# Linear attention: the inverted denominators in four PSUM banks, divided in two steps

**Profile.** How to read it: one execution, slowest core, us unless ns; L and a number is a source line. 1 busy time by engine, 2 the same in 40 slices (tenths; PEclk the granted TensorE clock), 3 DMA queues, 4 the chain that set the end, 5 groups by cost and what they waited for, 6 DMA issues and landing times. The chain is left out here.

```text
span 624.7 us, 11690 instructions
## 1 busy us (share of the span) xinstructions
PE 549.4 (88%) x4038; PEld 477.0 (76%) x4038; DVE 409.6 (66%) x1042; ACT 279.0 (45%) x590; POOL 228.2 (37%) x342
## 2 busy tenths in 40 slices
PE   5899948799999999999999867588897999999973
PEld 4799837787888889898989654366785999988862
DVE  2498975868788886888788877745584423322166
ACT  1543334544646464564645434645310555545310
POOL 2367781502121211212112112862013777777400
PEclk9999967999999998999999997699998999999988
DMA  7312113000000000000000520502001333333277
GB/s 229 90 51 68 34 52 101 1 1 3 1 1 2 1 2 1 2 1 2 1 3 1 163 91 12 165 27 77 1 2 42 98 106 103 106 106 101 86 224 214
DMA packets 27444, 37.03 MB, mean 59 GB/s; under 512 B 4541, under 2 KB 22782, under 8 KB 27390
## 3 DMA queue, kind: packets, MB, share of 16 engines
q1 hardware_dynamic: 23166, 24.78, 12.9%
q0 software_dynamic: 4224, 11.54, 5.9%
HBM read 25.95 MB, written 10.35 MB: 58 GB/s over the span
## 5 line engine op out<-in xcount | busy, mean ns | idle before, releaser
L2749 DVE TENSOR_TENSOR w1raw<-ps,w1raw 128x192 f32<-128x192 f32 x43 | 15.4, 357 | 69.1 <-ACT w1raw L2529 69.1
L670 PE MATMUL ps<-b_x_hi,wa_hi 128*128 128x288 f32 x192 | 57.7, 301 | 0.5 <-PEq L104 0.5
L1643 POOL TENSOR_TENSOR c_rstd<-c_ve,mhalf 128x2 f32<-128x2 f32 (+2 forms) x20 | 13.5, 674 | 121.8 <-DVE c_ve L564 121.8
L671 PE MATMUL ps<-b_x_lo,wa_hi 128*128 128x288 f32 x192 | 57.3, 298 | 0.0
L672 PE MATMUL ps<-b_x_hi,wa_lo 128*128 128x288 f32 x192 | 57.0, 297 | 0.0
L2818 POOL DMA_INDIRECT kv<-x_rows,r_src_i x43 | 41.8, 971 | 27.2 <-issue 10.7
L1710 POOL TENSOR_TENSOR w1raw<-w1raw 128x288 f32<-128x288 f32 x16 | 16.6, 1054 | 80.5 <-DVE w1raw L1400 80.5
L2342 PE MATMUL ps<-w,w1raw 96*128 x172 | 44.6, 381 | 1.3 <-ACT w1raw L2541 1.3
L1394 DVE TENSOR_TENSOR w1raw<-ps,decay 128x960 f32<-128x960 f32 x32 | 36.9, 1152 | 6.0 <-PE ps L1039 5.1
L670 PEld LDWEIGHTS ps<-b_x_hi,wa_hi 128*128 128x128 f32 x192 | 36.6, 191 | 1.3 <-issue 0.9
L1262 ACT ACTIVATE c_xn<-hres,c_shift,c_rstd 128x256 f32<-128x256 f32 x18 | 9.9, 594 | 60.6 <-POOL c_shift L1652 60.6
(11 more groups left out here) (393 smaller groups left out, 1634.5 us busy)
## 6 DMA issues: line engine op xcount, KB each, us to landing
d_x<-y_rows SPq DMA_DIRECT2D x18, 256.0 KB, 3.9
w1raw<-in_W_t SPq DMA_DIRECT2D x8, 384.0 KB, 6.4
x_rows<-w1raw SPq DMA_DIRECT2D x6, 384.0 KB, 2.5
a_xt<-in_x_t SPq DMA_DIRECT2D x8, 256.0 KB, 3.6
a_xfl<-in_x_flat SPq DMA_DIRECT2D x8, 256.0 KB, 2.7
out<-hres SPq DMA_DIRECT2D x16, 128.0 KB, 3.5
w<-in_W_t SPq DMA_DIRECT2D x8, 192.0 KB, 4.7
w1raw<-in_Ws_t SPq DMA_DIRECT2D x1, 768.0 KB, 9.4
```

Of the source, the lines that this page charges most:

```text
L670: nc.tensor.matmul(out, x_hi, w_hi, start=start, stop=False)
L671: nc.tensor.matmul(out, x_hi, w_lo, start=False, stop=False)
```

**Starting point.**

| | us |
|---|---|
| time, median of 3 runs | 631.09 (630.64 to 634.8) |
| time of the profiled execution | 626.41 |
| span of the profiled execution | 624.7 |
| TensorE matmul busy | 549.4 (88%) |
| VectorE busy | 409.6 (66%) |
| ScalarE busy | 279.0 (45%) |
| GpSimd (POOL) busy | 228.2 (37%) |
| mean granted TensorE clock | 0.958 of full speed |

**Task.**

```
q = phi(x @ W_Q.T);  k = phi(x @ W_K.T);  v = x @ W_V.T        # phi(u) = elu(u) + 1
per row t:  S = gamma * S + outer(k_t, v_t)
            z = gamma * z + k_t
            num = S . q_t
            den = sum(z * q_t) + EPS                           # one number per head and row
gate = sigmoid(x @ W_g.T + b_g)
y = (num / den) * gate;  out = y @ W_O.T
```

**Patch.** Strip 1 gets a bank of its own, as do the others: strips 0, 1, 2, 3 go to banks 4, 2, 5, 3, all four side by side with no wait between them. The division is two instructions of 576 columns: strips 0 and 2 out of banks 4 and 5, then strips 1 and 3 out of banks 2 and 3. scores(b, 1), which writes banks 4 and 5, waits for the first of them only. Because banks 2 and 3 are now written, spread_out waits for `rows_read` in the first batch and for the feed-forward sum of unit b - 2 (`h2_done`), and output_text(3), which writes bank 2, waits for both divisions of batch 4.

```diff
             def spread_out(b):
                 pe.wait_ge(gate_read, 2 * (b + 1))
                 pe.wait_ge(rd_done, b + 1)
+                if b == 0:
+                    pe.wait_ge(rows_read, 2)
+                ge(pe, h2_done, b - 1)
                 for c in range(DP):
-                    for j in (0, 2, 3):
+                    for j in range(NP):
                         rows = slice(QR * j, QR * j + QR)
-                        mm = nc.tensor.matmul(ps[:, (4, None, 5, 7)[j], c * DW:(c + 1) * DW], spread[rows, c, :],
+                        mm = nc.tensor.matmul(ps[:, (4, 2, 5, 3)[j], c * DW:(c + 1) * DW], spread[rows, c, :],
                                               rd[rows, :], start=True, stop=True)
                         if c == DP - 1 and j:
                             mm.then_inc(spread_done, 1)
-                pe.wait_ge(spread_done, 3 * b + 1)
-                for c in range(DP):
-                    first = T + c % 2 * DW
-                    mm = nc.tensor.matmul(ps[:, 4 + c // 2, first:first + DW], spread[QR:2 * QR, c, :], rd[QR:2 * QR, :],
-                                          start=True, stop=True)
-                mm.then_inc(spread_done, 1)
 
             def scores(b, j):
                 if j == 0:
                     pe.wait_ge(phi_done, NP * (b + 1))
                 elif j == 1:
-                    pe.wait_ge(sg_done, 3 * (b + 1))
+                    pe.wait_ge(sg_done, 2 * b + 1)
                 else:
                     pe.wait_ge(masked, NP * b + j - 1)
                 col = 0
@@ -1070,6 +1067,8 @@
 
             def output_text(b):
                 pe.wait_ge(h2_done, b)
+                if b < LAST:
+                    pe.wait_ge(sg_done, 2 * (b + 2))
                 for j in range(NP):
                     mm = split_products(nc, ps[:, 2, 0:D], y_hi_text[:, j, :], y_lo_text[:, j, :],
                                         wo_hi[:, j, :], wo_lo[:, j, :], j == 0, j == NP - 1)
@@ -1421,12 +1420,11 @@
             def divide(b):
                 dve.wait_ge(gate_read, 2 * (b + 1))
                 dve.wait_ge(spread_done, 3 * b + 2)
-                nc.vector.tensor_tensor(sg[:, 3, :], ps[:, 7, 0:T], sg[:, 3, :], ALU.mult).then_inc(sg_done, 1)
-                dve.wait_ge(spread_done, 3 * b + 3)
                 s = sg[:, 0:NP:2, :]
                 nc.vector.tensor_tensor(s, ps[:, 4:6, 0:T], s, ALU.mult).then_inc(sg_done, 1)
-                s = sg[:, 1, :].rearrange("p (h c) -> p h c", h=2)
-                nc.vector.tensor_tensor(s, ps[:, 4:6, T:T + T // 2], s, ALU.mult).then_inc(sg_done, 1)
+                dve.wait_ge(spread_done, 3 * b + 3)
+                s = sg[:, 1:NP:2, :]
+                nc.vector.tensor_tensor(s, ps[:, 2:4, 0:T], s, ALU.mult).then_inc(sg_done, 1)
```

**Predicted.** TensorE's queue was taken to bound the attention loop. Seven batches saving 7.9 us, less 0.9 us in batch 0 and 0.1 us at output_text, gave -6.9 us: 631.09 to 624.2 us, range 620.5 to 628.0.

**Effect.** New time over old: 0.9888, so faster.

The changed kernel takes 625.7 us (median of 4, 622.7 to 625.87), the kernel before 631.49 us beside it; the ratio is 0.9888 (95% interval 0.9849 to 0.9927). Two later pairings give 0.9866 (0.982 to 0.9913, 623.76 against 632.33 us) and 0.9863 (0.9803 to 0.9923). So the change saves 1.1 to 1.4%, 6 to 9 us.

A forecast was written before the change was run, and what follows sets the result against it.

The forecast's parts named there:

- The saving per batch: Spreading on TensorE's queue: 2.20 us becomes 1.07, saving 1.13 us a batch, 7.9 us over seven batches (5.6 to 8.2).
- The third rival: Spreading: four strips run at the engine's rate, 0.33 us more in each of eight batches; 626.8 us, 10 in 100.
- the Trainium skill's 3.07 times: Spreading: the skill's speedup for four row tiles, not 4; by it four strips would take 1.45 us.
- The cover of the division: Batches 1 to 7: the first division ends 0.66 us before TensorE asks for the scores, so it costs nothing.
- The hidden case: Loop: a chain through VectorE, POOL and ScalarE sets the step, only batch 0's loss is left; 632.0 us, 5 in 100.
- the turns: Spreading: all 32 passes run one behind the other, 4.45 us instead of 2.20; +19 us, 650 us, 4 in 100.
- Batch 0: First batch: the spreading waits for ScalarE's copies of bank 3, making the batch 0.9 us longer (0.8 to 1.0).
- The second rival: Batch 0: the clock falls there while the other stretch stays, losing 1.5 us; 625.7 us, 14 in 100.
- output_text: Wait for both divisions ahead of output_text, acting once, at b = 3: costs 0.1 us (0 to 0.2).
- The first rival: Batch 4: the stretch at clock 0.50, which costs 1.5 us, goes away; -8.4 us, 622.7 us, 25 in 100.
- The sign of being wrong: Loop: wrong if batches are not closer, or the clock between 119 and 346 us changes by more than one low-clock stretch.
- The sum: Whole kernel: -7.9 + 0.9 + 0.1 = -6.9 us, from 631.09 to 624.2 us; the forecast keeps 42 in 100.

The follow-up runs named there:

- twice: The changed kernel with every spreading done twice, the second time over the first with the same values; ratio to the kernel before 0.9998.
- after_third: The changed kernel without any edit, traced a third time; 28.92 us between the first two spreadings.
- own_banks_again: The changed kernel with strips 1 and 3 in free banks 6 and 7 in batch 0, no copy wait there, second run; 620.87 us, ratio to before 0.9821.
- wait_only: The kernel before plus one wait: batch 0's spreading waits for the copies of bank 3; 637.91 us, ratio 1.0082.
- before_third: The kernel before without any edit, traced a third time; no time of its own is given under this name.
- own_banks_first: The changed kernel with strips 1 and 3 in free banks 6 and 7 in batch 0, copy wait moved to batch 1; 619.69 us, ratio to before 0.9814.
- busy_first: The changed kernel with six products nobody reads ahead of batch 0's wait; 620.7 us, ratio to before 0.9822.

**Why the prediction was right.**

The time (624.2 us forecast; 625.7, 623.76 and 623.34 us measured) and the sign hold, and the steps that carry them do so one by one.

*The saving per batch.* Forecast 1.13 us; the distances of the spreadings shrink by 30.53 - 29.35 = 1.18, 1.18, 1.20 and 1.21 us where both clocks are full. The queue is held 1.06 us, not 1.07, and the strips run side by side at one strip's speed: 32 passes in 1.13 us. The 0.04 us that the sum misses is not in the queue's hold (2.20 - 1.06 = 1.14); I have not placed it. (A slip in the forecast's working changes nothing: 0.139 us a pass is 1.11/8, where it has 1.12/8.)

*The third rival, and the Trainium skill's 3.07 times.* Four strips give 4 x 1.11/1.13 = 3.9 times here, at 72 columns. The figure of the Trainium skill (TensorE: Matmul & The Clock Gate, Measured speedup vs the span model) is for 512 columns, which no run here shows.

*The cover of the division.* Forecast 0.66 us ahead, measured 0.65 us; both_divisions, which lets the scores wait for the second division and so uses it up, costs 0.06 us a batch.

*The hidden case and the turns.* The distances of twice exclude the first, the 1.13 us the second.

*Batch 0.* Forecast 0.9 us at full clock, 1.0 us in after_third. The second rival, that the clock falls there, came true in all three traces of after, with 33.3 to 34.5 us to batch 1's spreading; it was sized at 1.5 us and cost 2.8 us in the first of them (34.5 against 30.7 + 1.0). But the step that tied the fall to the new wait failed: before falls there as well (32.3, 32.4 us), and own_banks_again falls without the wait. What the wait adds is its 1 us, or, where the drop lasts through it, 2 us against before with a drop (34.5 against 32.4).

*output_text.* Forecast 0.1 us. The timeline of batch 4 after, VectorE and TensorE:

```profile
243.69 0.75 DVE L1427 TENSOR_TENSOR w1raw<-ps,w1raw 128x576 f32<-128x576 f32 x1
...
244.22 0.28 PE L672 MATMUL ps<-b_wo_hi,b_y_lo 128*128 128x256 f32 x1
244.59 0.36 PE L670 MATMUL ps<-b_wo_hi,b_y_hi_text 128*128 128x256 f32 x1
```

0.37 us between two products that stand 0.12 us apart elsewhere: 0.25 us, mis-sized by 0.15. The second division ends at 243.69 + 0.75 = 244.44 there, 0.1 us after output(3, 1) would have gone on, as forecast; what was left out is the further 0.15 us from the end of the division to the start of the product that waited for it. Without clock drops (wait_only against after) the distance of batch 4 to 5 shrinks by 34.14 - 33.27 = 0.87 us and not 1.18; the gap is most of that difference.

*The first rival.* It came true beyond its size: not one stretch of 1.5 us went, but all of the loop's. In before_third they cost 33.56 - 30.55 = 3.0, 1.5 and 1.5 us in batches 1, 2 and 4, against wait_only, which has none. That they went because the spreading is half as long is not shown. For it: own_banks_first, busy_first and after_third, with the short spreading, have none, with a clock in batch 0 (0.87 to 1.00) like that of the three traces of before, which have one to three. Against it: wait_only has the spreading of before and twice one of 2.02 us, and neither has a drop between 150 and 345 us. Both have a long one in batch 0 (0.61 and 0.50), which may be the reason; no run separates the two.

*The sign of being wrong.* The prediction also says that it is wrong if the clock between 119 and 346 us changes by more than one such stretch. That sign was met in the first pair of traces: the 3.4 us of batch 4 went and 10 us in batch 0 came. The time held all the same, since the one gave 1.5 us and the other took 2.8.

*The sum.* At full clock the six distances shrink by 187.65 - 180.80 = 6.85 us (wait_only against after, added up), the stretch from batch 7's spreading to the next block by 0.9 us (50.5 to 49.6, means of three traces), and batch 0 gives back 1.0: 6.75 us, where 6.9 was forecast. The 0.9 us are not at full clock (0.87 to 0.93 before, 0.95 to 0.96 after), so some of them may be clock too. The drops in the loop and in batch 0 come on top. The mean distance sum of the three traces of before is 191.2, so its drops in the loop cost 3.55 us, and after has none. In batch 0 the drops cost before 31.8 - 30.7 = 1.1 us and after 34.1 - 31.7 = 2.4 us, 1.3 more. Together 6.75 + 3.55 - 1.3 = 9.0 us. That this is the difference of the means from L1005 to the next block (273.5 to 264.5) is no test, since the parts are cut from the same traces; the medians of the longest pairing, measured apart from them, differ by 8.6 us. The terms at full clock were right, but for output_text. The clock, which the forecast left as it was, added some 2 us by these traces; three of each kernel are few to say how often each drop falls, and the first pairing's 5.8 us shows how far the draws of the clock, behind the loop too, can hide it. That 625.7 us came so near 624.2 is therefore in part luck.

**What to carry to other kernels.**

If small products in different row groups each have a bank, put them side by side on the queue and drop the wait: here 32 passes cost what 8 cost. Before taking a bank, look who still reads it in the first round: here one wait in batch 0 gave back 1.0 us at full clock, nearly a batch's saving, and two banks that were free at that moment avoided it. When clock drops move between executions, compare distances inside the loop at full clock, and trace each kernel more than once: the two first spans, 0.6 us apart, said nothing of a gain of some 6 to 9 us.

**What was not expected of the hardware.**

A strip queued behind three others still overlaps them: 24 passes and then 8 more took 1.63 us, not 2.23, and the queued strip's first pass started ahead of nine that were queued before it. The clock fell to 0.50 behind 2.2 us of narrow passes (32 rows by 72 columns) with no idle time ahead of them, in batch 4 of all three traces of before, and never behind 1.1 us of them in batches 2 to 7; but in wait_only and twice, 2.0 to 2.2 us of them went by in batches 1 to 7 without a fall. And with six products nobody reads, TensorE came back to full clock at 122 and not at 129 us, in the one trace that there is.
